# Reordering the softmax of a head on VectorE and ScalarE in an attention and expert kernel

## The edit

In ScalarE's list the four exponentials of head h+3 now stand first, before the high halves of head h+1; before, three of them stood behind these and the fourth behind the high half of the head output. In VectorE's list the four maxima of head h+3 stand together at the start; the low half of the output of head h-1 and the extra work between heads follow, then the three low halves of head h+1, the low half of rows, and the inverse.

```diff
 # ScalarE
             def attention(b):
                 for h in range(NH):
+                    if h + AHEAD < NH:
+                        exps(b, h + AHEAD)
                     if h + 1 < NH:
                         transposed_p(b, h + 1)
...
-                    if h + AHEAD < NH:
-                        exps(b, h + AHEAD, STRIPS[:3])
                     head_hi(b, h)
-                    if h + AHEAD < NH:
-                        exps(b, h + AHEAD, STRIPS[3:])
 # VectorE
             def attention(b):
                 before, after = b > 0, b + 1 < B
-                for h in range(NH):
-                    if h + AHEAD < NH:
-                        maxima(b, h + AHEAD, STRIPS[:3])
-                    if h + 1 < NH:
-                        transposed_p(b, h + 1, (0, 1))
-                    if before and h in (LN2_AT, LN2_AT + 1):
-                        rows_lo(ln2_n(b - 1), h - LN2_AT)
-                    if after and h in (LN1_AT, LN1_AT + 1):
-                        rows_lo(ln1_n(b + 1), h - LN1_AT)
-                    if h + AHEAD < NH:
-                        maxima(b, h + AHEAD, STRIPS[3:])
-                    if h + 1 < NH:
-                        transposed_p(b, h + 1, (2,))
-                    head_lo(b, h)
-                    if h + AHEAD < NH:
-                        inverse(b, h + AHEAD)
+                def between_heads(h):
                     if before:
-                        if h == 0:
-                            dve.wait_ge(x_updated, 2 * b)
-                            statistics(ln2_s(b - 1), (b - 1) * TT)
                         if h == LN2_AT + 2:
                             router_logits(b - 1)
...
+                for h in range(NH):
+                    if h + AHEAD < NH:
+                        maxima(b, h + AHEAD)
+                    if h > 0:
+                        head_lo(b, h - 1)
+                        between_heads(h - 1)
+                    elif before:
+                        dve.wait_ge(x_updated, 2 * b)
+                        statistics(ln2_s(b - 1), (b - 1) * TT)
+                    if h + 1 < NH:
+                        transposed_p(b, h + 1)
+                    if before and h in (LN2_AT, LN2_AT + 1):
+                        rows_lo(ln2_n(b - 1), h - LN2_AT)
+                    if after and h in (LN1_AT, LN1_AT + 1):
+                        rows_lo(ln1_n(b + 1), h - LN1_AT)
+                    if h + AHEAD < NH:
+                        inverse(b, h + AHEAD)
+                head_lo(b, NH - 1)
+                between_heads(NH - 1)
```

## The computation

```python
q = _rope((x @ Wq.T).reshape(B, S, NUM_HEADS, HEAD_DIM).transpose(0, 2, 1, 3))
k = _rope((x @ Wk.T).reshape(B, S, NUM_KV_HEADS, HEAD_DIM).transpose(0, 2, 1, 3))
...
scores = jnp.einsum('bhqd,bhkd->bhqk', q, k) * scale      # scale = 1 / sqrt(128)
scores = jnp.where(causal[None, None], jnp.float32(-jnp.inf), scores)
attn = jax.nn.softmax(scores, axis=-1)
out = jnp.einsum('bhqk,bhkd->bhqd', attn, v)
...
return out @ Wo.T
```

## The kernel as it stood

| before | |
|---|---|
| time, median of 3 runs | 1469.62 us (1469.01 to 1471.14) |
| the profiled execution's own time | 1466.87 us |
| its span | 1465.2 us |
| TensorE busy (PE) | 1310.2 us, 89% |
| VectorE busy (DVE) | 1275.3 us, 87% |
| ScalarE busy (ACT) | 791.3 us, 54% |
| GpSimd busy (POOL) | 865.4 us, 59% |

### Its profile

One profiled execution on the slowest core, in us unless ns is written; L12 is line 12 of the kernel. 1 busy time (PEld: TensorE's weight loads), 2 busy tenths in 40 slices (PEclk: granted clock), 3 DMA queues, 4 the chain that ended last, 5 costly groups with the idle time before them and its releaser, 6 DMA issues. The chain is left out here.

```text
span 1465.2 us, 29472 instructions
## 1 busy us (share of the span) xinstructions
PE 1310.2 (89%) x9791; PEld 901.2 (62%) x9791; DVE 1275.3 (87%) x2908; ACT 791.3 (54%) x2207; POOL 865.4 (59%) x1072
## 2 busy tenths in 40 slices
PE   2779999999999999999999999999999159999960
PEld 0346666666666666666666666666667148888840
DVE  5888789899989989998999899898884868999968
ACT  3258637843872586378438825863786234444420
POOL 0465458657856774786578567747864140356555
PEclk7899999999999999999999999999999579999985
DMA  6450131123104210411241043004131452344437
GB/s 241 103 156 1 30 80 37 34 70 93 46 1 105 69 34 19 112 44 34 57 103 48 2 101 73 26 16 117 44 145 69 102 173 66 100 128 129 125 114 264
DMA packets 78655, 121.31 MB, mean 83 GB/s; under 512 B 11711, under 2 KB 49730, under 8 KB 77388
## 3 DMA queue, kind: packets, MB, share of 16 engines
q1 hardware_dynamic: 66604, 96.18, 24.2%
q0 software_dynamic: 7680, 19.06, 3.8%
q10 hardware_dynamic: 4224, 4.19, 0.8%
HBM read 49.96 MB, written 29.57 MB: 54 GB/s over the span
## 5 line engine op out<-in xcount | busy, mean ns | idle before, releaser
L562 POOL TENSOR_TENSOR pr<-pr,rinv 128x512 f32<-128x512 f32 (+3 forms) x512 | 368.2, 749 | 177.9 <-DVE rinv L942 177.9
L552 POOL TENSOR_TENSOR rot<-rot,rt 128x512 f32<-128x512 f32 x160 | 209.3, 1313 | 190.0 <-DMA rt<-rot 189.1
L701 ACT ACTIVATE pr<-ps,negm 128x512 f32<-128x512 f32 (+3 forms) x512 | 270.1, 546 | 49.3 <-DVE negm L937 49.1
L708 ACT ACTIVATE pt_hi<-ps 128x512 f16<-128x512 f32 (+1 forms) x384 | 174.8, 528 | 102.7 <-PE ps L1377 101.6
L687 ACT CAST qk_hi<-rot 128x512 f16<-128x512 f32 x160 | 99.2, 620 | 235.7 <-POOL rot L552 235.7
L937 DVE TENSOR_REDUCE negm<-ps 128x1 f32<-128x512 f32 (+3 forms) x512 | 222.1, 478 | 0.0
L948 DVE SCALAR_TENSOR_TENSOR pt_lo<-ps,pt_hi 128x512 f16<-128x512 f32 (+1 forms) x384 | 214.7, 591 | 5.7 <-ACT pt_hi L708 2.9
L919 DVE TENSOR_TENSOR rot<-ps,ropes 128x1024 f32<-128x1024 f32 x160 | 194.5, 1221 | 26.1 <-PE ps L1275 19.4
L1377 PE MATMUL ps<-ident,pr 128*128 128x128 f32 x1280 | 163.4, 275 | 7.0 <-DVE pt_lo L948 6.4
L1273 PE MATMUL ps<-qk_hi 128*128 128x512 f16 (+3 forms) x512 | 154.9, 303 | 10.9 <-ACT pr L701 9.0
L1273 PE MATMUL ps<-pt_hi,v_hi 128*128 128x512 f16 (+3 forms) x512 | 153.7, 300 | 0.1
(11 more groups left out here) (197 smaller groups left out, 3056.2 us busy)
## 6 DMA issues: line engine op xcount, KB each, us to landing
rt<-rot SPq DMA_DIRECT2D x320, 128.0 KB, 2.3
xt<-expert_in SPq DMA_DIRECT2D x80, 130.0 KB, 2.1
yk<-results SPq DMA_DIRECT2D x16, 512.0 KB, 6.8
stage<-w_t SPq DMA_DIRECT2D x4, 1408.0 KB
expert_in<-hm_b SPq DMA_DIRECT2D x8, 512.0 KB, 5.3
xt<-expert_in SPq DMA_DIRECT2D x32, 128.0 KB, 2.1
out<-yo ACTq DMA_DIRECT2D x8, 512.0 KB, 5.3
rows_b<-mod_rows SPq DMA_DIRECT2D x8, 384.0 KB, 3.9
```

The lines of the kernel that those rows point to most:

```text
L552: nc.gpsimd.tensor_tensor(rt1[:, r, :], rt1[:, r, :], rt2[:, r, :], ALU.subtract).then_inc(qk_rotated, 1)
L562: last = nc.gpsimd.tensor_tensor(p, p, rinv[:, slot, i:i + 1].to_broadcast([128, w]), ALU.mult)
L701: nc.scalar.activation(pr[:, slot, P_AT[i]:P_AT[i] + w], ps[:, bank, col:col + w], ACT.Exp, bias=negm[:, slot, i:i + 1], accum_out=rsum[:, ...
L708: nc.scalar.activation(pt_hi[:, h % 2, at:at + w], ps[:, bank, 0:w], ACT.Copy, scale=PSCALE).then_inc(probs_t_hi, 1)
```

## Expected

It took a ring of VectorE, ScalarE and TensorE, one turn per head, as the limit. Plain heads win 2.3 us, heads with rows lose 0.8, net 1 to 1.5 per batch, 8 to 12 over eight: 1460 us, range 1440 to 1484.

## Measured

Run time went up by 1.6%.

The kernel became slower: 1491.53 us median (1490.04 to 1495.7), against 1469.63 us; the ratio is 1.0159 with a 95% interval of 1.0147 to 1.0171. The span of the profiled execution grew from 1465.2 to 1488.4 us.

What follows compares the result with a forecast made beforehand.

Steps and rivals of the forecast that it cites:

- A plain head: In the attention stage, a head without extra work goes from 5.35 to about 5.0 us; six or seven win 0.35 each.
- the new ring: VectorE and ScalarE: maxima, four exponentials, first high half, three low halves, inverse, next maxima; 5.06 us, slightly less with overlap.
- TensorE's waits for exponentials: In the attention stage, weight loads held up about half a microsecond per head; the most that can be won, 47 us.
- Extra work between heads: On VectorE in the attention stage, it hides in the wait for the exponentials, up to about a microsecond.
- Heads with rows: Low halves of transposed rows (0.68 us) lie in the ring; heads about 5.6 us, four losing some 0.2 each.
- The way to the other side: Rival: four VectorE-ScalarE hand-overs per turn cost 0.1 us each; plain 5.4, rows 6.0, time about 1485 us; slower chance 0.32.

## Afterwards

### Why the prediction was wrong

The main cause of the 22 us: TensorE's list waits, ahead of three jobs, for work of VectorE that the change made later, and everything behind these waits comes later too. The jobs are the transposes of layer-norm rows, the router's logits and its counts. With those three moved behind the head's product in TensorE's list, and the rest of the change kept, the time fell from about 1491 to 1472.9 us: some 18 of the 23 us lost on that chip.

Ahead of rows and logits TensorE waits for the low half of the previous head's output, and the change put this behind the next head's four maxima in VectorE's list: 28 waits ahead of rows, 25.6 us by TensorE's records, where the kernel before had none. Ahead of the counts it waits for the router's marks (5.8 us in the seven attention stages that have counts, 1.1 before). No maxima stand there; the two instructions that write the marks took 0.75 us longer beside GpSimd's multiplication, which now starts before them.

The forecast was 1460 us, a gain, with a chance of 0.32 that the kernel would be slower. Point by point:

- A plain head, the prediction said, goes from 5.35 to about 5.0 us. This step failed at its first number. It was read from one turn right behind the copy of the router's logits (675.08 us), in which VectorE waited 0.87 us for the high half of the head's output. The first batch, which has no router work, shows what a plain head took; there that wait was 0.5 us. Timeline of VectorE before:

```profile
112.04 1.35 DVE L937 TENSOR_REDUCE negm<-ps 128x1 f32<-128x512 f32 x3
...
117.01 1.35 DVE L937 TENSOR_REDUCE negm<-ps 128x1 f32<-128x512 f32 x3
```

  And after, with the first exponential and the high halves on ScalarE:

```profile
115.60 1.65 DVE L935 TENSOR_REDUCE negm<-ps 128x1 f32<-128x512 f32 x4
...
120.58 1.66 DVE L935 TENSOR_REDUCE negm<-ps 128x1 f32<-128x512 f32 x4
...
116.29 0.69 ACT L701 ACTIVATE pr<-ps,negm 128x512 f32<-128x512 f32 x1 [0.59 <-DVE negm L935]
...
118.32 1.37 ACT L708 ACTIVATE pt_hi<-ps 128x512 f16<-128x512 f32 x3
```

  It is 4.97 us before and 4.98 after. The sum of the new ring (5.06 us, "a little less" with overlap) met this, but not term by term: the first maximum is the widest and took 0.69 us to the first exponential, not the 0.48 of the mean over four widths, and the first high half 0.65 to the first low half, not 0.53; the exponentials took 2.03 instead of 2.18 and the low halves 1.53 instead of 1.77, as neighbours overlap. That the errors cancel is partly luck. And there was nothing to win against: 0.35 us in six or seven heads of each batch did not exist.

- TensorE's waits for exponentials, half a microsecond per head, were named as the most that can be won. Those waits did go (5.9 us to 0.3 in one stage), and TensorE took plain heads in 4.58 us. But only until it met the ring: with 4.98 us a turn, VectorE and ScalarE cannot keep up, and TensorE waits at the next meeting point. In the first batch its steps are 4.58 us from head 1 to head 4 and 4.98 to 4.99 from head 5 to head 9. A wait that goes is worth no more than the next limit leaves, and the ring's 4.98 us is no shorter than the 4.97 us of before.

- Extra work between heads was to hide in VectorE's wait for the exponentials. For VectorE's own time that holds in the main: router work such as the search for the chosen experts (8 instructions, 0.7 us) fits there. What was overlooked is who waits for that work. The sum had VectorE and ScalarE in it, and not the waits in TensorE's list for the low half of the head before (28 waits, 25.6 us ahead of rows alone) and for the router's marks. This is the step that cost the time.

- Heads with rows were to take about 5.6 us, as the low halves of rows lie in the ring. They took 5.58 us. But cutting these low halves to an eighth left the changed kernel at 1490.9 us, as TensorE's delayed scores gave 5.53 us in the same steps. With TensorE freed, the cut was worth 12.7 us (1472.9 to 1460.2), against 1.0 us, within the noise, in the kernel before. So this term was right as a limit. The freed kernel lies 5 us above the kernel before with these low halves, and 8 us below it without them.

- The way to the other side, hand-overs of 0.1 us each, named a near time (1485 us) with a wrong mechanism: a plain turn would have taken 5.4 us, and it took 4.98. Summed from its own terms (0.05 us in six or seven plain heads and 0.6 in four heads with rows, in eight batches) it comes nearer to 1491 than to 1485, and that it then meets the measured time is luck.

- The clock was in no term. TensorE's granted clock fell to 0.5 for 6.8 us in the last attention stage of the changed kernel, behind and between waits of 1.98 and 1.16 us, and not in the kernel before. That stage lost 4.4 us; how much of it is the clock was not measured by itself.

"TensorE: Matmul & The Clock Gate" of the Trainium skill says (The mechanism) that matmuls start and end in program order. By that rule a product whose operands are ready still stands behind a transpose that waits, and this trace agrees: after the change the low halves for head 4's product were done at 668.1 us, and it began at 670.85 us, 0.49 us behind the rows that had waited 1.71 us. "Perfetto Trace Analysis" of the Trainium skill advises (Optimization Strategy) to find the gaps on the engine in question and the semaphore that ends each. Here those gaps, after and not before, named the cause; in the attention stages before the change the low half of the head ended no wait of TensorE that shows, and the marks one of 1.1 us, so they had to be read from the program.

What stays open: whether GpSimd's multiplication is what makes the marks slower; the clock's share of the last attention stage; the 2.3 us behind it, which go with a longer stretch at the lower clock that one kernel with the old order shows too; and whether moving the rows and the router work behind the product would help the kernel before as well, which was not tried (the one such wait in its attention stages is the 1.1 us).

### What to carry to other kernels

When work on one engine is moved later in its list, look up every wait on it in the other engines' lists, waits that cost nothing today too: an engine that works in order passes one late semaphore on to all that stands behind it. Take the price of a "plain" step from several steps that agree, in a stretch without extra work, and not from one. And where two limits give nearly the same step time, removing one of them can show nothing while the other stands: the shorter low halves of rows gave 0 us alone and 12.7 us once TensorE was free. Try them together before one is called harmless. Look at the granted clock before a run that differs by a few microseconds is explained by the order of the work.

### What the runs showed that was not expected

Freeing one of three waiting points gave nothing, and freeing the other two gave 12 us: with the rows alone moved the kernel took 1495.0 us, with logits and counts alone 1478.8, with all three 1472.9. Middle attention stages in which the clock stayed at 1.0 say the same: 82.0, 80.6 and 80.1 us, against 82.1 in the changed kernel. A delay that one waiting point no longer takes is handed to the next that is left.

Some steps, alone or with the one behind, were 1.4 to 1.7 us longer than the same steps of the other batches. In each of these places there is a stretch of 3.4 us in which TensorE's granted clock was 0.5, behind or between waits of TensorE of 0.9 to 2.0 us; most waits of that length were followed by none. They stood in the traces with the rows alone moved (three), with logits and counts alone (one) and with the low halves of rows alone cut (two).

TensorE's plain head of 4.58 us beside the ring's 4.98 leaves 0.4 us per head that neither order of the two other engines reaches.
